# Output projection in two orders: its last two column blocks row by row, with loads and the next stage's first tiles moved to match

## What was changed

The tiles n = 32 to 63 are taken row by row: both remaining column blocks of row 0, then of row 1, and so on. Loads of WO's blocks 2 and 3 are spaced out by the tile count (block 3 is now needed at n = 33). Three quarters of the second half of WO's block 0 are issued earlier, one quarter where the whole was. The gathering of statistics, the quantising and the turning of the last stage's first four rows are attached to earlier tiles (48, 51, 54, 57 for quantise, where they were 56, 58, 60, 62). Buffers of the last stage change places: x rows 2 and 3, the turned tiles and one set of S go where the first half's gathered input lay; weights wr 8 to 13 go where WO's block 2 and the start of block 3 lie, and so are loaded only after tile 63's matmuls, interleaved with rows 4 to 6.

```diff
--- before.py
+++ after.py
@@ -227,14 +227,14 @@
     M.wo = [None] + [at("wo%d" % k, 10240, BF16, 20 * (k - 1)) for k in (1, 2, 3)]
     M.xs = [at("xs%d" % i, 512, F32, kb) for i, kb in enumerate((60, 62, 188, 190, 192, 194, 142, 144))]
 
-    kbs = [128, 148, 152, 156, 132, 136, 164, 168, 64, 68, 72, 76, 80, 84]
+    kbs = [128, 148, 152, 156, 132, 136, 164, 168, 20, 24, 28, 32, 36, 40]
     wr = [at("wr%d" % c, 4096, F8, kb) for c, kb in enumerate(kbs)]
-    x2 = [at("z%d" % i, D, F32, kb) for i, kb in enumerate((0, 8, 20, 28, 104, 112, 120))]
+    x2 = [at("z%d" % i, D, F32, kb) for i, kb in enumerate((0, 8, 64, 72, 104, 112, 120))]
     y2 = at("yy", D, F32, 196)
-    xq2 = at("xqq", D, F16, 36)
-    xqT2 = [at("xqqT%d" % i, D, F16, kb) for i, kb in enumerate((96, 100, 16, 40))]
+    xq2 = at("xqq", D, F16, 80)
+    xqT2 = [at("xqqT%d" % i, D, F16, kb) for i, kb in enumerate((16, 84, 88, 92))]
     M.S = [[at("S%d_%d" % (g, i + 1), 1024, F16, kb + 2 * i) for i in range(4)]
-           for g, kb in enumerate((88, 44))]
+           for g, kb in enumerate((96, 44))]
     M.bst2 = at("bst2_", 24 * NTL, F32, 160)
     M.ext = [at("ext%d" % i, 4 * NTL, F32, 161.5 + 0.25 * i) for i in range(2)]
     M.tok = [at("tok%d" % i, NTL, F32, 162 + 0.0625 * i) for i in range(10)]
@@ -383,7 +383,9 @@
 
 def wo_tile(n):
 
-    return n % NTL, n // NTL
+    if n < 32:
+        return n % NTL, n // NTL
+    return (n - 32) // 2, 2 + n % 2
 
 
 def turned(f, j):
@@ -504,8 +506,8 @@
         sp.wait_ge(S.wo_ev, n + 1)
         sp.dma_start(out=M.s_x2[rows(tb), os * 512:(os + 1) * 512],
                      in_=M.xs[n % NXS][:]).then_inc(S.xs_st[n % NXS], 16)
-        if n in (57, 59, 61, 63):
-            turn_xq(1, (n - 57) // 2)
+        if n in (49, 52, 55, 58):
+            turn_xq(1, (n - 49) // 3)
         if 4 <= n < 60:
             load_xs(n + 4)
     for j in range(4, NTL):
@@ -523,7 +525,8 @@
 
 def wait_x2(eng, S, j):
 
-    eng.wait_ge(S.xs_st[j % NXS], 16 * ((48 + j) // NXS + 1))
+    for n in (NTL + j, 32 + 2 * j, 33 + 2 * j):
+        eng.wait_ge(S.xs_st[n % NXS], 16 * (n // NXS + 1))
 
 
 def gpsimd_program(po, M, S):
@@ -624,6 +627,9 @@
     def load_gat_one(c):
         po.dma_start(out=M.gat[1][c], in_=M.s_g[rows(c), half(1)]).then_inc(S.gb_in, 16)
 
+    po.wait_ge(S.g_sum, 4 * 19)
+    po.wait_ge(S.gt_mm, gate_done(19, P2))
+    po.dma_start(out=M.wo0[1][:, 1280:5120], in_=M.WO[0][:, 6400:10240]).then_inc(S.wo0_ga_in[1], 16)
     po.wait_ge(S.gt_mm, gate_done(19, P7))
     for c in (12, 13, 14):
         load_gat_one(c)
@@ -632,7 +638,7 @@
     load_gat_one(15)
     load_gat_one(16)
     po.wait_ge(S.gt_mm, gate_done(19, P4))
-    po.dma_start(out=M.wo0[1][:], in_=M.WO[0][:, 5120:10240]).then_inc(S.wo0_ga_in[1], 16)
+    po.dma_start(out=M.wo0[1][:, 0:1280], in_=M.WO[0][:, 5120:6400]).then_inc(S.wo0_ga_in[1], 16)
     load_gat(1, 0, 10, S.gb_in)
     po.wait_ge(S.g_ga, 39)
     po.wait_ge(S.g_exp, 39)
@@ -646,27 +652,31 @@
 
     for i in range(4):
         po.wait_ge(S.xs_in[i], 16)
-    for k in (1, 2, 3):
+    for k, first, apart in ((1, 0, 1), (2, 8, 3), (3, 20, 2)):
         for i in range(4):
-            po.wait_ge(S.wo_ev, 4 * (k - 1) + i)
+            po.wait_ge(S.wo_ev, first + apart * i)
             o = slice(i * 2560, (i + 1) * 2560)
             po.dma_start(out=M.wo[k][:, o], in_=M.WO[k][:, o]).then_inc(S.wo_in[k], 16)
     for g in (0, 1):
         po.wait_ge(S.wt_st[g], 256)
     for c in range(8):
-        po.wait_ge(S.wo_ev, 14 + 2 * c)
-        if c == 4:
-            po.wait_ge(S.wo_mm, 16)
+        po.wait_ge(S.wo_ev, 28 + 2 * c)
         load_wr(c)
+        if c in (4, 6):
+            load_x(po, M, S, 1, (c - 4) // 2)
     po.wait_ge(S.wo_mm, 48)
-    for j in range(4):
-        load_x(po, M, S, 1, j)
-    po.wait_ge(S.wo_mm, 56)
-    for c in range(8, 14):
+    load_x(po, M, S, 1, 2)
+    load_x(po, M, S, 1, 3)
+    po.wait_ge(S.wo_mm, 64)
+    for c in (10, 11):
         load_wr(c)
-    po.wait_ge(S.wo_mm, 64)
-    for j in (4, 5, 6):
-        load_x(po, M, S, 1, j)
+    load_x(po, M, S, 1, 4)
+    for c in (8, 9):
+        load_wr(c)
+    load_x(po, M, S, 1, 5)
+    for c in (12, 13):
+        load_wr(c)
+    load_x(po, M, S, 1, 6)
     for j in range(NTL - 1):
         store_x(po, M, S, 1, j)
         if j + NX[1] < NTL:
@@ -881,7 +891,7 @@
             pe.wait_ge(S.g_c21, 19)
         for c in range(10):
             wo_mm(n, c)
-    pe.wait_ge(S.wo0_ga_in[1], 32)
+    pe.wait_ge(S.wo0_ga_in[1], 48)
     pe.wait_ge(S.g_out, 39)
     for n in range(8):
         for c in range(10, KH):
@@ -890,7 +900,7 @@
     pe.wait_ge(S.gb_in, 144)
     for n in range(8, 64):
         tb, os = wo_tile(n)
-        if n in (16, 32, 48):
+        if n in (16, 32, 33):
             pe.wait_ge(S.wo_in[os], 64)
         pe.wait_ge(S.wo_ev, n - 7)
         for c in range(KH):
@@ -1227,7 +1237,7 @@
 
         j = 4 * g
         v.wait_ge(S.dve_step, step.n)
-        v.wait_ge(S.bs_done, 52 + j)
+        v.wait_ge(S.bs_done, 40 + 2 * j)
         for k in range(4):
             step(v.bn_aggr(M.mv2[:, 2 * (j + k):2 * (j + k) + 2], M.bst2[:, 24 * (j + k):24 * (j + k) + 24]))
         for i, what in ((0, MAX2), (1, MIN2)):
@@ -1528,13 +1538,13 @@
         v.tensor_tensor(M.xs[n % NXS][:], M.pr[wo_slot(n)][:, (n % 2) * 512:(n % 2 + 1) * 512],
                         M.xs[n % NXS][:], ALU.add).then_inc(S.wo_ev, 1)
         stats(n)
-        if n in (51, 55, 59, 63):
-            gather((n - 51) // 4)
-        if n in (52, 56, 60):
-            settle((n - 52) // 4)
-        if n in (56, 58, 60, 62):
-            quantise(1, (n - 56) // 2)
-        if n == 62:
+        if n in (39, 47, 55, 63):
+            gather((n - 39) // 8)
+        if n in (40, 48, 56):
+            settle((n - 40) // 8)
+        if n in (48, 51, 54, 57):
+            quantise(1, (n - 48) // 3)
+        if n == 60:
             sums_x(0, 0)
             sums_x(0, 1)
     settle(3)
```

## The program it belongs to

```python
def ffn(x, weight):                       # run before and after the attention block
    alpha = max(mean(abs(weight)), 1e-8)
    w_q = clip(round(weight / alpha), -1, 1)
    beta = max(max(abs(x), axis=-1) / 127, 1e-8)
    x_q = clip(round(x / beta), -127, 127)
    return (x_q @ w_q.T) * alpha * beta

def attn(x, Wl, bl, Wr, br, conv_w, conv_b, Wa, ba, Wi, bi, lam, Wo, bo):
    left = gelu(x @ Wl + bl)              # 2048 -> 2560
    u = causal_conv4(x @ Wr + br) + conv_b
    right = rg_lru(u, Wa, ba, Wi, bi, lam)   # two 2560x2560 gates, scan over tokens
    return (left * right) @ Wo + bo       # 2560 -> 2048

x = x + 0.5 * ffn(layernorm(x), weight)
x = x + attn(layernorm(x), ...)
x = x + 0.5 * ffn(layernorm(x), weight)   # x: 8 x 2048 x 2048, float32
```

## Baseline

| | us |
|---|---|
| three timed runs | 2001.65, 2091.2, 2345.28 |
| the profiled execution's own time | 2001.0 |
| span of its slowest core (core 2) | 1999.4 |
| spans of all eight cores | 1985.0 to 1999.4 |
| PE busy | 1882.9 (94%) |
| VectorE busy | 1052.4 (53%) |
| matmuls of the output projection, both halves | 141.8 + 138.8 |
| matmuls of the last stage, reading S | 115.5 |

### Profiler output for the unedited kernel

One profiled execution on the slowest core, in us unless ns is written; L12 is line 12 of the kernel. 1 busy time (PEld: TensorE's weight loads), 2 busy tenths in 40 slices (PEclk: granted clock), 3 DMA queues, 4 the chain that ended last, 5 costly groups with the idle time before them and its releaser, 6 DMA issues.

```text
span 1999.4 us, 23763 instructions; the slowest of 8 cores (1985.0 to 1999.4 us)
## 1 busy us (share of the span) xinstructions
PE 1882.9 (94%) x8886; PEld 860.8 (43%) x8886; DVE 1052.4 (53%) x1212; ACT 770.4 (39%) x706; POOL 166.5 (8%) x284
## 2 busy tenths in 40 slices
PE   1589999999999999999999999999997999969998
PEld 0244444444444444444444444444443444424443
DVE  6756651545441221046655656656654485646554
ACT  4688774332332111125566566566560000011110
POOL 2000100000001332000000000000010000100000
PEclk9999999999999999999999999999998999989999
DMA  9576553555436998213433433433379985684763
GB/s 306 195 176 198 182 145 85 106 100 89 74 64 128 176 194 175 64 43 74 105 82 77 106 71 72 95 66 77 76 195 224 219 246 121 219 196 145 218 190 116
DMA packets 135810, 274.56 MB, mean 137 GB/s; under 512 B 69264, under 2 KB 73488, under 8 KB 123280
## 3 DMA queue, kind: packets, MB, share of 16 engines
q0 software_dynamic: 34912, 182.99, 39.7%
q1 hardware_dynamic: 100784, 90.04, 16.6%
HBM read 233.67 MB, written 98.57 MB: 166 GB/s over the span
## 4 chain that ended last, share of the span: by engine, by line
PE 87%; DMA 6%; DVE 2%; ACT 2%; issue 1%; POOL 0%; another core or an unknown queue 0%; DVEq 0%; SPq 0%; ACTq 0%; POOLq 0%
PE pp L855 28%; PE pp L791 28%; PE pp L868 11%; PE pp L728 10%; PE pp L679 9%; DMA wf<-WfT 2%; PE pp L806 2%; DMA xqqT<-xqq 2%; DMA wo<-WO 1%; PE pp L748 1%; DMA s_x<-x 0%; DMA x<-xN 0%; ACT wq L1014 0%; POOL wf L546 0%; DVE wf L1356 0%
## 5 line engine op out<-in xcount | busy, mean ns | idle before, releaser
L791 PE MATMUL pp<-znT,wp 128*128 128x512 bf16 x2560 | 552.9, 379 | 0.0
L791 PEld LDWEIGHTS pp<-znT,wp 128*128 128x128 bf16 x2560 | 250.4, 98 | 301.6
L679 PE MATMUL pp<-wq,xqT 128*128 128x512 fp8e4 x1024 | 226.7, 382 | 3.5 <-ACT wq L1014 2.9
L855 PE MATMUL pp<-u,gs 128*128 128x512 bf16 x760 | 170.1, 379 | 2.1 <-DVE pp L1503 2.1
L855 PE MATMUL pp<-u,wgt 128*128 128x512 bf16 x760 | 170.2, 379 | 0.0
L855 PE MATMUL pp<-tu,gs 128*128 128x512 bf16 x760 | 170.2, 379 | 0.0
L1404 DVE SCALAR_TENSOR_TENSOR uacc<-rin,vecs,uacc 128x2048 f32<-128x2048 f32 x40 | 94.1, 2352 | 137.4 <-ACT uacc L1054 135.3
L679 PEld LDWEIGHTS pp<-wq,xqT 128*128 128x128 bf16 x1024 | 100.1, 99 | 123.5 <-issue 8.3
L868 PE MATMUL pp<-wo,gatA 128*128 128x512 bf16 x640 | 141.8, 384 | 12.0 <-DMA wo<-WO 11.1
L868 PE MATMUL pp<-wo,gatB 128*128 128x512 bf16 x640 | 138.8, 379 | 0.0
L728 PE MATMUL pp<-wr,S 128*128 128x512 fp8e4 x512 | 115.5, 385 | 21.1 <-DVE S L1275 21.1
(11 more groups left out here) (150 smaller groups left out, 2037.7 us busy)
## 6 DMA issues: line engine op xcount, KB each, us to landing
wp<-WP POOLq DMA_DIRECT2D x40, 512.0 KB, 5.9
wgt<-WG POOLq DMA_DIRECT2D x20, 960.0 KB, 9.3
x<-xN POOLq DMA_DIRECT2D x16, 1024.0 KB, 6.6
wf<-WfT POOLq DMA_DIRECT2D x16, 1024.0 KB, 34.4
s_x<-x POOLq DMA_DIRECT2D x16, 1024.0 KB, 5.5
s_x<-vbo POOLq DMA_DIRECT2D x16, 1024.0 KB, 11.7
xs<-s_x SPq DMA_DIRECT2D x64, 256.0 KB, 6.8
s_x<-xs SPq DMA_DIRECT2D x64, 256.0 KB, 6.3
```

The source lines that it names most:

```text
L679: return pe.matmul(p[:, q * 512:(q + 1) * 512], M.xqT[0][j % len(M.xqT[0])][:, c * 128:(c + 1) * 128], M.wqh[h][c][:, q * 512:(q + 1) * 51 ...
L791: mm = pe.matmul(M.pr[n % 4][:, q * 512:(q + 1) * 512], M.wp[b % 4][:, i * 128:(i + 1) * 128], M.znT[:, o:o + 512], start=(i == 0), stop=( ...
L855: mm = pe.matmul(slot[:, k:k + 512], left[:, o + c * 128:o + (c + 1) * 128], right, start=(fresh and c == 0), stop=(c == 9), skip_group_ch ...
```

## Forecast, written ahead of the run

The prediction took the kernel to be bound by PE, with two holes around the change. From 2001 us it took 23.4 for the hole and 3 for WO's block 0, and added 4 for P3: about 1979 us, range 1966 to 1997.

## Measured

Faster: a run takes 0.82% less time than it did.

| | before | after |
|---|---|---|
| the profiled execution's own time, us | 2001.0 | 1985.1 |
| span of the slowest core, us | 1999.4 (core 2) | 1983.3 (core 1) |
| spans of all cores, us | 1985.0 to 1999.4 | 1967.3 to 1983.3 |
| median of all timed runs, us | 2046.4 (6 runs) | 1986.4 (6 runs) |

The ratio of after to before is 0.9918, with a 95% interval of 0.9902 to 0.9933: 16.4 us less on 2001, between 13.4 and 19.6. The two medians stand farther apart because some of the runs behind them were taken while one die ran at a lower clock; the ratio leaves those out.

The account below looks back on a forecast made before the run.

Parts of the forecast that it names:

- The hole behind the last stage's first product: Between projection and last stage, PE's 21.1 us wait for sums S and 2.3 us of slow product go: 23.4 us gained.
- The spacing takes away no wait of PE: In the projection, spacing the loads of WO's blocks 2 and 3 removes no PE wait and should add none.
- more lead: Row 1 is turned some ten tiles before P5 wants its sums: over 40 us, against turns of 11 to 22 us.
- The load of the first weight block's second half in two pieces: At PE's 11.1 us wait for WO's block 0, three quarters issued ahead of the other gathers gain only about 3 us.
- The new wait for the weights of P3: In the last stage, wr 8 and 9 are issued only after tile 63, so P3 waits about 4 us.
- The rival, three waits of 10 us each: Loads after tile 63 collide with last stores and turns; P3, P7, P4 each wait about 10 us, ending near 2008 us.

## Looking back

### Why the predicted gain was too large, point by point

The forecast was 1979 us, 22 us less than before; measured were 16.4 us less (ratio 0.9918, interval 0.9902 to 0.9933), with a median of 1986.4 us. The direction and the class (within 2%) were right, the size a third too high.

**The main cause.** The time fell because bulk loads were moved away from small transfers on which PE depends. (1) The turns, the transposing transfers of the last stage's first four rows, are no longer in flight together with its 3 MB of weights and 3 MB of rows: they landed in 4.4 to 7.4 us, where before the third of them took 7.5 to 22.0 us on the eight cores, and the last stage took 201.1 us in the mean of the cores where it had taken 213.1. (2) The weights of the projection's last two column blocks no longer come in without a gap, so that residual tiles arrive in time, and PE's wait for them, 3.3 us in the mean, is gone. The old kernel with nothing changed but these two timings (bulk loads held until the four turns had landed, weight blocks spaced by the tile count) had a ratio of 0.9918 (0.9894 to 0.9942), the same as the whole change. With the first timing alone it was 0.9947; the second alone was not run. So neither the row-by-row order nor the earlier quantising is needed for the measured gain, within some 5 us: in the mean of the profiles they may add 3.5 us. The early turns do matter inside the changed kernel, where the bulk loads go out at the last tile whatever happens: with the turns put back to their old tiles the fourth took 25.4 us on core 0, and the ratio was 0.9949.

**The hole behind the last stage's first product: right that it closes, its price mis-sized.** There PE idled for sums (S) of turned rows. The prediction took the hole of the slowest core, 21.1 us, and 2.3 us for the slow product behind it, 23.4 us in all, as what the kernel would gain. This is the step that failed. The hole was 5.7 to 21.1 us on the eight cores, 11.0 in the mean, and the metric is the slowest core: with 21.1 taken off core 2, another is slowest. The trace of before had it: core 5 ended at 1997.0 with a hole of only 8.0 us and a slow product of 5.9 us behind it, where 3.6 is the usual, so taking both away on every core leaves it slowest at 1986.7 us, 12.7 us less and not 23.4. The rest of the 16.4 us is of the size of what the prediction put at nothing, the wait for residual tiles (3.8 us on core 5). The size of core 2's hole was in part chance: the turn that it waited for was issued only 0.4 us ahead of 3 MB of row loads and took 22.0 us, while on the four cores where it had a lead of 1.1 to 2.9 us it took 7.5 to 9.8, and on the three others 13.5 to 14.9.

**"The spacing takes away no wait of PE": wrong.** This was said from the slowest core, whose wait for residual tiles was 0.9 us. Six others waited 3.0 to 5.4 us, between 1575 and 1593 us. With the spacing of the last two weight blocks put into the old kernel, on top of the held loads, no core waited for residual tiles any more, the projection fell from 294.3 to 288.1 us and the ratio from 0.9947 to 0.9918. The two errors partly cancel: too much for the hole, nothing for this.

**Why the hole was there: only half seen.** The prediction blamed the turns for coming late and counted on more lead. Swapping VectorE's order, so that the first sums stood ahead of the quantising that waits for a turn, gained nothing (1.0003): the wait moved two products on. Holding back only the 3 MB of rows beside the third turn gave 0.9959, with that turn late as ever: it landed in 4.4 to 5.0 us on all eight cores. It is the bulk loads in flight beside it that made the turn slow. While core 2's took its 22.0 us, the DMA engines were 91% busy; they moved 432 packets (3.15 MB) of the rows and 2368 packets (1.05 MB) of SyncE's queue, most of them under 512 B, as those of a turn are. The turns are issued by SyncE and the bulk loads by GpSimd. The Trainium skill, on its page "DMA: Bandwidth & Descriptors", in the section on queues, rings and completion order, says that each DMA engine takes turns between the queue rows that have work for it, one packet at a time.
**The load of the first weight block's second half in two pieces: not settled.** The prediction gave it 3 us. The waits for it and for the gathers were 8.5 us in the mean with the split and 12.6 us without, but the timed ratio without it was 0.9918 again (0.9898 to 0.9937). On the slowest core after the change the last quarter took 32.1 us to land, where the whole had taken 27.6 on the slowest core before.

**The new wait for the weights of P3, the last stage's fifth product: mechanism right, size too large.** The prediction gave it 4 us, from row loads that took 18.2 us to land. It was 2.3 us on the slowest core, 0 to 3.3 on the eight, 1.2 in the mean. The 18.2 us, too, were those of core 2; on the other seven cores the same three loads took 8.4 to 11.7 us (median). The rival, three waits of 10 us each, did not come: the six weight loads landed in 12.5 us (median) and the three rows in 15.0.

### What to carry to other kernels

Where the metric is the slowest of several cores, read every wait on all of them: what removing a hole is worth is the old maximum less the new maximum of (end less hole), not the largest hole. Before reordering the work around a slow small transfer, look at what else is in flight beside it: holding back or spacing the bulk loads until they are needed was a few changed waits on one engine here, and gave as much, within 5 us, as a new order of tiles, new places for the buffers and earlier work together. When an order on an engine is changed to hide a wait, follow the wait: here it came back two products later.

### What the runs showed of the hardware that was not expected

- A transposing transfer of one 128 x 2048 tile in float16 (512 KB) inside SBUF landed in 4.4 us, now and then up to 7.8, when no bulk load was in flight, in 7.5 to 22.0 us beside 3 MB of rows, and in 21.4 to 26.0 us when 3 MB of weights and 3 MB of rows were issued by another engine within some 3 us of it.
- The same program spreads over the cores: the wait for the sums was 5.7 us on one core and 21.1 us on another in one execution. It was under 8.1 us where the turn had been issued 1.1 us or more ahead of the bulk loads, and 12.8 us or more where it had not. Once the first four turns met none of those 6 MB, the last stage took 199.5 to 203.7 us on the eight cores, where it had taken 207.7 to 223.2.
- DMA engines that are busy from end to end do not show who suffers: from 1520 to 1600 us they were 96% busy at 203 GB/s before, and 99% busy at 216 GB/s with the spaced loads (core 0), nearly the same, yet 15 tiles were stored in the one and 22 in the other.
